# One block of attention sums is issued one group of weights later

**Profile.** How to read it: one execution, slowest core, us unless ns; L and a number is a source line. 1 busy time by engine, 2 the same in 40 slices (tenths; PEclk the granted TensorE clock), 3 DMA queues, 4 the chain that set the end, 5 groups by cost and what they waited for, 6 DMA issues and landing times.

```text
span 260.5 us, 5474 instructions
## 1 busy us (share of the span) xinstructions
PE 241.8 (93%) x2020; PEld 188.9 (73%) x2020; DVE 159.2 (61%) x448; ACT 134.0 (51%) x241; POOL 107.4 (41%) x172
## 2 busy tenths in 40 slices
PE   7579999999779999999999988999899999999995
PEld 3245568897557677686677666587788889898994
DVE  3996839336968888877888888538974421200011
ACT  2157698436466766767577647742348361604100
POOL 4449775704115668655768673300420480000000
PEclk9999999999999999999999999979999999999999
DMA  6645202465567878777666642754000001000011
GB/s 181 181 112 138 51 3 64 117 154 147 127 164 185 198 173 172 172 173 190 174 165 163 177 106 41 203 155 133 1 4 0 0 0 63 0 30 30 7 57 60
DMA packets 22256, 27.80 MB, mean 107 GB/s; under 512 B 7255, under 2 KB 18461, under 8 KB 22229
## 3 DMA queue, kind: packets, MB, share of 16 engines
q1 hardware_dynamic: 18533, 22.29, 33.1%
q0 software_dynamic: 3168, 4.97, 8.3%
q10 hardware_dynamic: 528, 0.20, 0.3%
HBM read 5.84 MB, written 1.57 MB: 28 GB/s over the span
## 4 chain that ended last, share of the span: by engine, by line
PE 65%; DVE 11%; ACT 7%; DMA 6%; SPq 4%; issue 2%; ACTq 2%; POOL 2%; POOLq 0%
PE ps L1481 12%; PE ps L1465 11%; PE ps L1240 6%; PE ps L1306 6%; PE ps L1131 5%; PE ps L1282 4%; DMA qop<-bias 3%; ACT pm L732 3%; DVE bias L924 3%; PE ps L1205 3%; PE ps L1311 2%; SPq L345 2%; PE ps L1353 2%; ACTq L712 2%; PE ps L1375 2%
## 5 line engine op out<-in xcount | busy, mean ns | idle before, releaser
L943 DVE TENSOR_REDUCE nmax<-ps 98x2 f32<-98x392 f32 x96 | 52.7, 565 | 19.1 <-PE ps L1240 17.4
L732 ACT ACTIVATE pm<-ps 98x784 f32<-98x784 f32 x48 | 38.9, 826 | 15.8 <-PE ps L1282 15.6
L1240 PE MATMUL ps<-kop,qop 126*98 126x196 f32 x192 | 36.7, 275 | 3.1 <-DMA qop<-bias 1.5
L1240 PEld LDWEIGHTS ps<-kop,qop 126*98 126x98 f32 x192 | 25.3, 164 | 10.4 <-DVE nmax L943 4.0
L1481 PE MATMUL ps<-w2t,gl 128*128 128x192 f32 x192 | 31.7, 326 | 0.0
L1481 PEld LDWEIGHTS ps<-w2t,gl 128*128 128x128 f32 x192 | 31.4, 190 | 0.3
L809 ACT ACTIVATE gl<-ps,b 128x512 f32<-128x512 f32 x24 | 16.5, 687 | 28.9 <-PE ps L1465 28.6
L1087 DVE TENSOR_TENSOR xn<-ps,xres 128x384 f32<-128x384 f32 x8 | 4.5, 558 | 36.2 <-PE ps L1481 36.2
L1282 PE MATMUL ps<-qop,kop 128*98 128x196 f32 x192 | 25.8, 256 | 0.7 <-ACT pm L732 0.7
L948 DVE TENSOR_REDUCE nmax<-ps 120x1 f32<-120x316 f32 x48 | 22.2, 482 | 4.4 <-PE ps L1246 3.4
L1131 PE MATMUL ps<-ht,bias 128*128 128x512 f32 x48 | 21.6, 595 | 2.8 <-ACT ht L635 1.4
(11 more groups left out here) (164 smaller groups left out, 482.9 us busy)
## 6 DMA issues: line engine op xcount, KB each, us to landing
qop<-hl SPq DMA_DIRECT2D x12, 196.0 KB
kop<-hl SPq DMA_DIRECT2D x12, 196.0 KB
qop<-bias POOLq DMA_DIRECT2D x5, 343.0 KB, 5.3
bias<-in_x SPq DMA_DIRECT2D x4, 384.0 KB, 4.5
xres<-in_x SPq DMA_DIRECT2D x4, 384.0 KB, 4.1
out<-xn SPq DMA_DIRECT2D x8, 192.0 KB, 1.9
kop<-kst SPq DMA_DIRECT2D x3, 477.8 KB
ot<-osb POOLq DMA_DIRECT2D x44, 32.0 KB, 2.1
```

The lines of the kernel that those rows point to most:

```text
L732: a.activation(pm[0:HALF, gi], ps[0:HALF, b0:b0 + 2, 0:2 * WIN], ACT.Exp).then_inc(s["exp_done"], 1)
L943: v_.tensor_reduce(nmax[0:HALF, h % 2, 2 * n:2 * n + 2], ps[0:HALF, bank, 0:2 * WIN].rearrange("p (t k) -> p t k", t=2), AX.X, ALU.max, ne ...
L1240: o = mm(ps[0:HALF, bank, WIN * t:WIN * (t + 1)], q[0:R_MAX, WIN * n + HALF * t:WIN * n + HALF * (t + 1)], kk[0:R_MAX, WIN * n:WIN * (n + ...
```

**Starting point.**

- time, median of 2 runs: 263.59 us (263.53 to 263.66)
- the profiled execution: 262.26 us
- its span: 260.5 us
- TensorE (PE) busy: 241.8 us, 93%
- VectorE (DVE) busy: 159.2 us, 61%
- ScalarE (ACT) busy: 134.0 us, 51%
- granted TensorE clock, mean: 0.993

**Task.**

```python
h = layer_norm(x, ln1_g, ln1_b)
win = windows(pad(h))                      # 14 x 14 tokens each
q, k, v = split(win @ qkv_w + qkv_b)       # 12 heads of 16
attn = (q * scale) @ k.T + bias_h + bias_w # relative position, 196 x 196
o = softmax(attn) @ v
x2 = x + unwindow(o @ proj_w + proj_b)
out = x2 + gelu(layer_norm(x2) @ mlp_w1 + mlp_b1) @ mlp_w2 + mlp_b2
```

**Change tried.** The sums over the third and fourth exponentials (groups 2 and 3, index 3) are issued after the sixth group of weights and the score piece behind it, not after the fifth. They then stand directly in front of the sums of the padded columns (index 4). All other instructions keep their order.

```diff
                     weights(h, gi)
                     scores_for_maxima(g)
-                    if gi in (2, 4, 5):
-                        sums(h, gi - 1)
+                    if gi == 2:
+                        sums(h, 1)
+                    elif gi == 5:
+                        sums(h, 3)
+                        sums(h, 4)
                     elif gi == 0 and h:
                         sums(h - 1, 5)
                     scores_for_maxima(g + 1)
```

**Predicted.** Attention rounds were taken as bound by TensorE's exponential wait and VectorE's release of three PSUM banks. Losses of 8 x 0.41 + 2 x 0.86 = 5.0 us, less 1 us, gave about +4 us: 267.4 us, range 264.6 to 268.9.

**Effect.** Change in run time: +1.6%.

The changed kernel takes 267.44 us (264.75 to 270.27 us in 11 runs), the kernel before on the same chip 263.22 us. The ratio is 1.0162 with an interval of 1.0112 to 1.0213: slower, by about 4.2 us. Times are medians of all executions; ratios, their intervals and mean clocks leave out the executions that were more than 1.5% above the fastest of their kernel.

A forecast was written before the change was run, and what follows sets the result against it.

The forecast's parts named there:

- the loss in the rounds: Attention heads: about 0.4 us per ordinary head, 0.86 us per delayed one, 5.0 us over eight and two rounds, about +4 net.
- the wait for the exponential: TensorE waiting before the third exponential's sums until ScalarE finishes: 2.7 us over seven heads, claimed to vanish.
- VectorE's gap of 0.49 us: VectorE's idle time in front of its third score piece in attention, claimed to vanish with the exponential wait.
- TensorE would wait for the bank: Third score piece: TensorE arrives before VectorE has freed its PSUM bank, so the gained time is spent waiting there.
- VectorE, with two pieces in hand, runs dry: Attention rounds: two blocks of sums run back to back while VectorE has only two pieces, 1.16 us, in hand.
- The new distance: Delayed piece to fifth piece: 2.57 us plus the moved block's 0.86 us gives 3.43 us, against 3.02 in an ordinary head.
- the delayed rounds: Two rounds where VectorE's extra work delayed the maxima, the next piece waiting for the bank; each predicted to lose 0.86 us.
- the 1 us taken off: Deduction from 5.0 us for better overlapping blocks, rounds with a later exponential, and the second to last head without score pieces.
- The strongest way to the other side: Attention rounds: TensorE, not VectorE, sets the round, the 2.7 us of waits come back in full, kernel takes 261 us.

**Why the prediction was right, and what in it was not.**

The forecast was slower by 4 us, to 267.4 us, and 267.44 us was measured. The mechanism held, but that the number agrees so closely is in part luck: the loss in the rounds was put at 4 us where the traces have 2.55 us, and a loss from TensorE's clock was not in the sum.

The main cause, shown: the wait of TensorE changed its partner instead of vanishing. A round is the time of one attention head; in it TensorE writes score pieces into three PSUM banks, and VectorE takes their maxima and so frees the banks. Before, TensorE did the block of sums for the third and fourth exponentials (after waiting 0.3 to 0.7 us for ScalarE) while VectorE still reduced the next head's first score pieces. Now it reaches the third piece early, stands until VectorE frees a bank, and has the block still to do before the fifth piece. VectorE's distance from the first to the fifth maximum went from 3.02 us on average (2.67 to 3.32 us) to 3.23 us in an ordinary round, and from 2.57 us to 3.23 us where VectorE had computed reciprocals first. With the old order put back in the two rounds with reciprocals it returned to 2.56 us there. With the other block of sums moved behind the fifth piece the distance fell to 2.83 us; that kernel still took 269.17 us, as the sixth maximum then waited 0.69 us for that block. At full clock the nine rounds behind the first lost 2.89 us, and the second to last head won 0.34 us: the new order costs 2.55 us by the traces. Executions of both kernels with equal mean clock differ by 2.7 to 3.5 us, which is near it. The first round was 0.76 us shorter in the profile of the changed kernel, but not by the change: in the profile of the kernel before TensorE waited there 1.10 us for a DMA, ahead of the moved block, and a kernel with the new order that met this wait took as long (4.10 against 4.07 us).

Step by step:

- That the wait for the exponential and VectorE's gap of 0.49 us would vanish: right. TensorE's 2.7 us of waits for the exponentials are gone; its waits for VectorE grew from 1.0 to 5.1 us.
- That TensorE would wait for the bank instead: right. The Trainium skill, "Trainium Kernel Development and Optimization", section Best Practices, says that consistent bubbles can mean that SBUF or PSUM ran out. The trace agrees for PSUM as far as TensorE's wait in front of the third piece goes: it comes back (0.34 us of waiting weight loads in the ordinary round shown, 1.08 and 1.16 us in the two with reciprocals) and ends when a maximum frees a bank. That a fourth bank would remove it no run here shows.
- That VectorE, with two pieces in hand, runs dry while TensorE does two blocks back to back: it does run dry, for 0.99 us in front of the fifth piece. But that the blocks stand back to back is not what costs: with a score piece put between them the distance grew from 3.23 to 3.50 us and the kernel took 270.49 us. What costs is that both stand between the third and the fifth piece.
- The new distance, put at the 2.57 us of the delayed rounds and the whole block, 0.86 us, so 3.43 us: too long by 0.2 us. The moved block adds 0.66 us; the two blocks take 1.20 us together (0.79 and 0.41 us in the chain that ended last), where 0.86 and 0.54 us had been read for them apart.
- The loss in the rounds, put at 8 x 0.41 us in ordinary ones and 2 x 0.86 us in delayed ones, 5.0 us: the mis-sized term. Seven ordinary rounds lost 1.60 us and the two with reciprocals 1.29 us at full clock, 2.89 us together. Of the 1 us taken off, the second to last head gave 0.34 us; that rounds in which the exponential came later lose less is right, and is contained in the 1.60 us (two of the seven changed by 0.01 and -0.08 us). So the new order costs 2.55 us by the traces instead of 4 us.
- TensorE's clock, a missing term: it stood at nothing in the sum. In the profiled execution it stood at half (1.2 GHz) for 3.4 us in a round in which TensorE had just waited 0.36 and 1.08 us for VectorE; the nine rounds with the same order and without that fall took 1.35 us less. Near the end of attention the half clock lasted 6.8 us instead of 3.4, and that stage was 1.67 us longer. The Trainium skill, "TensorE: Matmul & The Clock Gate", section What's actually happening, says that a gate sets the clock by how busy the engine has been recently. The fall after the wait agrees with that; the fall near the end does not show it, as the trace counts TensorE as busy all through there. That a fall comes in only some executions is seen here: a kernel with the same order and the same waits in that round stayed at full clock, and so did the next round of the profiled execution, with waits of 0.33 and 1.16 us.

What is shown of the clock and what is not: both profiles of the whole change have the fall in the same round, and the mean granted clock was 0.977 in 15 executions against 0.985 before. With twenty matmuls added in the waits the kernel took 264.62 us and one profile shows no fall. But a kernel that kept the change in all heads but the last had no fall there either, without added work. And four of the eight profiles have a further half-clock stretch before the first instruction whose place the change alters, so such stretches also come and go by themselves. So the waits that the change makes are a likely reason for the lower clock, not a proven one. The 4.6 us between the two profiles are 2.55 us by the order, 3.0 us by the clock (1.35 and 1.67 us) and -0.96 us ahead of and in the first round, which the change did not cause. Over the executions the clock's part is smaller, as they differ by 2.7 to 3.5 us at equal clock; its exact share is open. The longer half clock at the end is not tied to the order in the last head: it lasted 10.2 us in one kernel with the old order there, and 3.4 us in two kernels with the new one.

The strongest way to the other side, that TensorE sets the round and the waits come back in full for 261 us, did not happen: of the changed stretches only the second to last head gained.

**What to carry to other kernels.**

A wait in front of a block can be the place where the block costs least: before moving it, ask what the engine will wait for next, and whether the block was filling that time. Between engines that share a ring of banks, take the release of a bank as the beat of the round, and count all that stands between that release and the piece that the other engine needs next. Here it was cheaper to keep the two blocks of sums together than to put a piece between them. Look at the granted clock, of several executions and not of one profile, before believing that a sum of terms was right because the total was.

**What the runs showed of the hardware that was not expected.**

- With a score piece put between the two blocks TensorE took longer for the same matmuls, without a wait: 2.42 us from the third to the fifth piece instead of 2.15 us, and VectorE's distance was 3.50 us instead of 3.23 us.
- TensorE's clock fell to half near the end of attention in every profile here, while or up to 1.5 us after twelve pairs of matmuls with one column each had stood in a row, although the engine counts as busy all through; the stretch lasted 3.4, 6.8 or 10.2 us in different executions, and the stage took 12.6 to 12.7 us with the short one and 14.3 us with the long ones, to 14.6 us in one kernel. One execution of the kernel before had a mean granted clock of 1.000, so the fall does not come in all.
- The clock also fell to half in four of eight profiles for 3.4 us between 67.6 and 72.6 us, in a part that is the same in all eight kernels. Ahead of that place TensorE waited for VectorE for 0.62 and about 0.7 us in all eight, and the clock fell in four.
